# Attention, output projection and second FFN in one program, with sums divided in feature rows

### What does this kernel compute?

```python
def attn(x, Wq, bq, Wk, bk, Wv, bv, Wo, bo):     # 32 heads of 8, 8 key/value heads, causal
    q, k, v = x @ Wq + bq, x @ Wk + bk, x @ Wv + bv
    q, k = rope(q), rope(k)
    p = softmax(mask(q @ k.T / sqrt(8)))
    return (p @ v) @ Wo + bo

def ffn(x, w_gate, w_up, w_down):
    h = silu(x @ w_gate) * (x @ w_up)
    return keep_two_largest_of_four(h) @ w_down

x = x + 0.5 * ffn(layernorm(x))
x = x + attn(layernorm(x))
x = x + 0.5 * ffn(layernorm(x))
```

### What was edited?

Attention, projection and second FFN become one block. Each engine's program runs attention and then the FFN with no meeting between. The groups now go through the heads of batch 0 first, then those of batch 1 (before, the batches alternated). The sums are copied within the on-chip memory into feature rows (`num`, one row for a feature), which is the layout that the projection reads as its stationary operand, so no transposes are made. The denominators are collected (`den_rows`), inverted on VectorE, written eight times over to DRAM and read back as one row for a feature (`den`); those of the last heads are stored eight times by attention itself. GpSimd multiplies and splits. Four pairs of tiles are projected inside the last group, four in the FFN's first chunk. In both FFNs, gate's six products of a slice now precede up's six, with a signal after each.

```diff
+    def both_parts(self, dve, c):
+        dve.wait_ge(self.xt_done, c + 1)
+        for k in range(self.KT):
+            dve.tensor_copy(self.xt_hi[:, k, :], self.xt_ps[:, k, :]).then_inc(self.hi_ready, 1)
+        for k in range(self.KT):
+            self.low_parts(dve, c, k)
...
+            if blk == BLKS - 1 and j == J - 1:
...
+            else:
+                for w, ps in zip((wg, wu), gu[i]):
+                    for k in range(KT):
+                        last = normed.products(pe, c, k, [[part[:, k, blk, j, :] for part in w]], [ps[:]],
+                                               first_use=(blk == 0 and j == 0 and w is wg))
+                    last.then_inc(gate_done if w is wg else up_done, 1)
...
+                elif hidden:
+                    act.wait_ge(gate_done, (c * BLKS + blk) * J - c + j + 1)
...
+                    dve.wait_ge(up_done, (c * BLKS + blk) * J + j + 1)
                     dve.wait_ge(silu_ready, (c * BLKS + blk) * J + j + 1)
...
+class Output:
...
+    def store(self, queue, sums, g, qc, numerators=True, denominators=True):
...
+        for h in range(self.QPK):
+            rows = slice((first + h) * HD, (first + h + 1) * HD)
+            if self.direct(g) and denominators:
+                queue.dma_start(self.den[rows, k, cols], sums[qc][32 * h + HD:32 * h + 2 * HD]).then_inc(stored, 16)
+            if numerators:
+                queue.dma_start(self.num[rows, k, cols], sums[qc][32 * h:32 * h + HD]).then_inc(stored, 16)
+        if not self.direct(g):
+            row = self.den_row(b, k, qc) + first
+            queue.dma_start(self.den_rows[row:row + self.QPK], sums[qc][HD:P:32]).then_inc(stored, 16)
...
+        part = rows[:, piece * self.PIECE:(piece + 1) * self.PIECE]
+        dve.reciprocal(part, part).then_inc(self.inverted, 1)
...
+        sp.dma_start(self.inverse_rows[rows], self.den_rows[rows][:, None, :].to_broadcast([count, self.HD, self.N]))\
...
+                sp.dma_start(self.den[:, k, self.columns(b, qc)],
+                             self.inverse_rows[row:row + self.PER_K].rearrange("h d n -> (h d) n")).then_inc(self.spread_done[b], 16)
...
+    def split(self, pool, n):
...
+        pool.tensor_tensor(num, num, self.den[:, k, cols], ALU.mult).then_inc(self.quotient_ready, 1)
...
+        pool.tensor_copy(hi, num).then_inc(self.hi_ready, 1)
...
+        pool.tensor_tensor(self.at_lo[:, k, cols], num, hi.bitcast(F32), ALU.subtract).then_inc(self.lo_ready, 1)
...
+    def project(self, pe, pair):
...
+        for half in range(2):
...
+            for k in range(self.KT):
+                for at, wo in ((self.at_hi, self.wo[0]), (self.at_hi, self.wo[1]), (self.at_lo, self.wo[0])):
+                    last = pe.matmul(self.y_ps[pair % 2][:, half, :], at[:, k, rows], wo[:, k, :],
...
+    PAIR_AFTER = {1: 0, 2: 1, 5: 2, 6: 3}
+    TURN_AFTER = 7
+    INVERT = {GROUPS // 2 + 2: 0, GROUPS // 2 + 6: 1}
+    INVERT_AT = (6, 12, 18, 24)
+    SPLIT = {GROUPS // 2 + 3: (0, 1), GROUPS // 2 + 4: (2, 3), GROUPS // 2 + 6: (4, 5)}
...
+                if g == LAST and u in PAIR_AFTER:
...
+                    output.project(pe, PAIR_AFTER[u])
+                if g == LAST and u == TURN_AFTER:
+                    normed.transpose(pe, 0)
...
+        output.add(dve, 0, x_biased)
+        output.add(dve, 1, x_biased)
+        tiles_ready(dve, 0)
+        normed.statistics(dve, 0)
+        normed.normalise(dve, 0)
+        for piece in range(output.PIECES):
+            output.last_invert(dve, 0, piece)
+        output.add(dve, 2, x_biased)
+        output.last_split(dve, 0)
+        output.add(dve, 3, x_biased)
+        normed.both_parts(dve, 0)
...
+    def project(pe, blk, j):
+        pair = {(0, 0): 4, (0, 1): 5, (1, 1): 6, (1, 3): 7}.get((blk, j))
...
+    def fill(dve, blk, j):
...
+        if (blk, j) == (0, 1):
+            output.add(dve, 5, x_biased)
+            output.last_invert(dve, 1, 0)
+        if (blk, j) == (0, 2):
+            for piece in range(1, output.PIECES):
+                output.last_invert(dve, 1, piece)
+        if (blk, j) == (0, 3):
+            output.last_split(dve, 1)
...
+        run(nc, ctx, attention, ffn2)
```

More of the change, by code:

```diff
@@ L31, in make_identity, with run, _, __init__ @@
                        pattern=[[-1, P]], channel_multiplier=1).then_inc(signal, 1)
+Programs = namedtuple("Programs", "tensor scalar vector gpsimd sync")
+def run(nc, ctx, *phases):
+    block = ctx.enter_context(nc.Block())
+    @block.tensor
+    def _(pe):
+        for phase in phases:
+            phase.tensor(pe)
+    @block.scalar
+    def _(act):
+        for phase in phases:
+            phase.scalar(act)
+    @block.vector
+    def _(dve):
+        for phase in phases:
+            phase.vector(dve)
+    @block.gpsimd
+    def _(pool):
+        for phase in phases:
+            phase.gpsimd(pool)
+    @block.sync
+    def _(sp):
+        for phase in phases:
+            phase.sync(sp)
+class Region:
+    def __init__(self, nc, at):
+        self.nc, self.at = nc, at
+    def take(self, name, shape, dt, over=None):
+        if over is not None:
+            return self.nc.alloc_sbuf_tensor_at(name, shape, dt, offset=over)
+        size = 2 if dt == BF16 else 4
+        for n in shape[1:]:
+            size *= n
+        at = self.at
+        self.at += -(-size // 32) * 32
+        return self.nc.alloc_sbuf_tensor_at(name, shape, dt, offset=at)
+class Homes:
+    def __init__(self, usual, homes):
+        self.usual, self.homes = usual, homes
+    def take(self, name, shape, dt):
+        return self.homes.get(name, self.usual).take(name, shape, dt)
+def next_free(nc):
+    return -(-nc.sbuf_base // 32) * 32
+def banks(nc, groups):
+    with ExitStack() as listed:
+        return [[listed.enter_context(nc.psum_tensor(name, shape, F32)) for name, shape in group] for group in groups]
 class NormedChunks:
-    def __init__(self, nc, ctx, tag, x, ident, N, keep_all=False):
+    def __init__(self, nc, ctx, tag, x, ident, N, keep_all=False, region=None, xt_ps=None):
         self.keep_all = keep_all
@@ L48, in sb @@
         def sb(name, shape, dt):
+            if region is not None:
+                return region.take(f"{tag}_{name}", shape, dt)
             return ctx.enter_context(nc.sbuf_tensor(f"{tag}_{name}", shape, dt))
@@ L192, in ffn_phase @@
     assert BLKS == 2 and CHUNKS >= 3
[L194 to L249, removed]
@@ new lines, in sb, with pb, sem @@
+    def sb(name, shape, dt):
+        if joined:
+            return joined.region.take(f"{tag}_{name}", shape, dt)
+        return ctx.enter_context(nc.sbuf_tensor(f"{tag}_{name}", shape, dt))
+    def pb(name, shape, dt=F32):
+        return ctx.enter_context(nc.psum_tensor(f"{tag}_{name}", shape, dt))
+    def sem(name):
+        return ctx.enter_context(nc.semaphore(f"{tag}_{name}"))
+    normed = joined.normed if joined else NormedChunks(nc, ctx, tag, x, ident, N)
+    silu = sb("silu", [P, 2, N], F32)
@@ new lines, in ffn_programs @@
+    gu = joined.gu if joined else [[pb(f"{w}{i}", [P, N]) for w in ("gate", "up")] for i in range(2)]
+    y_ps = joined.y_ps if joined else pb("y_ps", [P, TPC, C])
+    gate_done = sem("gate_done")
+    up_done = sem("up_done")
+    silu_ready = sem("silu_ready")
+    h_ready = sem("h_ready")
+    abs_ready = sem("abs_ready")
+    dve_step = sem("dve_step")
+    hs_ready = sem("hs_ready")
+    hi_ready = sem("hi_ready")
+    lo_ready = sem("lo_ready")
+    hs_free = sem("hs_free")
+    y_done = sem("y_done")
@@ new lines, in ffn_programs, with before, tensor, gate_up @@
+    y_added = sem("y_added")
+    stored = sem("stored")
+    if first_loads:
+        x_loads, w_loads = first_loads
+        x_loaded = [sem(f"x_loaded{n}") for n in range(len(x_loads))]
+    def before(c, blk):
+        return (c, 0) if blk else (c - 1, 1)
+    def tensor(pe):
+        def gate_up(c, blk, j, first):
+            i = j % 2
+            if first and j == 1 and joined:
+                joined.take_bank(pe)
+            if not (first and j < 2):
+                pe.wait_ge(h_ready, (c * BLKS + blk) * J + j - 1)
+            if blk == BLKS - 1 and j == J - 1:
@@ L250, in gate_up @@
                 for k in range(KT):
                     last = normed.products(pe, c, k, [[part[:, k, blk, j, :] for part in w] for w in (wg, wu)],
[L252 to L255, removed]
+                                           [ps[:] for ps in gu[i]], first_use=False)
+                    if k == 0:
@@ L277, in stage @@
[L277 to L336, removed]
-                        high_part(*before(c, blk), j)
-            if first_loads:
-                w_loads.high_parts(act, 0)
-                w_loads.high_parts(act, 1)
@@ new lines, in gate_up, with down @@
+                last.then_inc(up_done, 1)
+            else:
[4 more added lines that the diff above has]
+                    last.then_inc(gate_done if w is wg else up_done, 1)
+        def down(c, blk, j):
+            if blk == 0 and j == 0:
```

(313 more changed lines are left out.)

1023 lines of the change are left out of this document (408 added, 615 removed).

### Where does the old version spend its time?

How to read it: one execution, slowest core, us unless ns; L and a number is a source line. 1 busy time by engine, 2 the same in 40 slices (tenths; PEclk the granted TensorE clock), 3 DMA queues, 4 the chain that set the end, 5 groups by cost and what they waited for, 6 DMA issues and landing times. The chain is left out here.

```text
span 904.3 us, 15835 instructions
## 1 busy us (share of the span) xinstructions
PE 809.4 (90%) x5199; PEld 478.8 (53%) x5248; DVE 742.4 (82%) x1929; ACT 498.2 (55%) x972; POOL 257.4 (28%) x320
## 2 busy tenths in 40 slices
PE   4999998498479999999999999999998679999985
PEld 3788887376323333333433333333332568878875
DVE  4999989777598888898888898888880475999886
ACT  6444442223217777777777777777778223543441
POOL 1152355346611221222221222221222000344250
PEclk9999999799779999999999999999999688999998
DMA  7000000236823321222221222321210210000001
GB/s 270 1 1 1 1 1 0 95 115 201 258 56 70 74 55 30 65 75 74 74 56 28 66 74 73 75 53 30 66 42 8 72 49 1 0 24 2 24 0 47
DMA packets 38977, 52.11 MB, mean 58 GB/s; under 512 B 3568, under 2 KB 29040, under 8 KB 37488
## 3 DMA queue, kind: packets, MB, share of 16 engines
q1 hardware_dynamic: 38896, 51.10, 19.9%
HBM read 22.78 MB, written 16.25 MB: 43 GB/s over the span
## 5 line engine op out<-in xcount | busy, mean ns | idle before, releaser
L1106 ACT ACTIVATE att_probs<-att_s_ps 128x512 f32<-128x512 f32 (+1 forms) x640 | 307.1, 554 | 99.2 <-PE att_s_ps L1012 84.4
L1069 DVE CUSTOM_DVE_ANT_0 att_scratch<-att_m_ps,att_causal 128x512 bf16<-128x512 f32 (+3 forms) x512 | 234.2, 486 | 30.8 <-PE att_m_ps L997 27.9
L997 PE MATMUL att_m_ps<-mk,mq 128*128 128x512 bf16 (+3 forms) x737 | 230.1, 334 | 21.7 <-PEq L519 11.3
L1012 PE MATMUL att_s_ps<-sq,sk 128*128 128x512 bf16 (+3 forms) x750 | 212.1, 328 | 7.7 <-ACT att_probs L1106 4.3
L1072 DVE TENSOR_REDUCE att_maxima<-att_m_ps 128x1 f32<-128x512 f32 x256 | 175.9, 687 | 13.1 <-PE att_m_ps L997 11.8
L1029 PE MATMUL att_o_ps<-att_probs,att_vs 128*32 128x512 f32 (+3 forms) x1536 | 156.8, 496 | 1.5 <-POOL att_probs L1175 1.1
L1175 POOL TENSOR_SCALAR_AFFINE_SELECT att_probs<-att_probs 128x512 f32<-128x512 f32 x128 | 79.3, 637 | 268.8 <-ACT att_probs L1106 268.8
L997 PEld LDWEIGHTS att_m_ps<-mk,mq 128*128 128x128 bf16 x768 | 73.0, 98 | 116.3 <-DVE att_maxima L1069 46.2
L1012 PEld LDWEIGHTS att_s_ps<-sq,sk 128*128 128x128 bf16 x768 | 71.2, 97 | 118.5 <-ACT att_probs L1106 80.2
L465 POOL TENSOR_TENSOR ffn_hs_lo<-ffn_hs,ffn_hs_hi 128x512 fp32r<-128x512 f32 x56 | 95.2, 1727 | 127.4 <-ACT ffn_hs_hi L314 127.4
L268 PE MATMUL ffn_y_ps<-wd_hi,ffn_hs_hi 128*128 128x256 f32 x256 | 74.1, 289 | 13.1 <-DVE x L400 9.4
(11 more groups left out here) (121 smaller groups left out, 1224.9 us busy)
## 6 DMA issues: line engine op xcount, KB each, us to landing
q_rows<-qkv_parts SPq DMA_DIRECT2D x24, 384.0 KB, 3.6
mq<-q_rows SPq DMA_DIRECT2D x16, 576.0 KB
sq<-mq SPq DMA_DIRECT2D x16, 576.0 KB
k_rows<-qkv_parts SPq DMA_DIRECT2D x12, 192.0 KB, 2.9
mk<-k_rows SPq DMA_DIRECT2D x16, 144.0 KB
sk<-mk SPq DMA_DIRECT2D x16, 144.0 KB
sum_tiles<-att_sums SPq DMA_DIRECT2D x128, 18.0 KB
tile_sums<-sum_tiles SPq DMA_DIRECT2D x16, 144.0 KB, 2.1
```

The lines of the kernel that those rows point to most:

```text
L997: pe.matmul(m_ps[bank][:, :n], mq[e][:, h, t * P:(t + 1) * P], mk[e][:, kc * N:kc * N + n], start=True, stop=True).then_inc(m_done, 1)
L1012: last = pe.matmul(s_ps[(u * QPK + h) % S_BANKS][:, at:at + w], sk[e][:, kb * P:(kb + 1) * P], sq[e][:, h, qc * N + q0:qc * N + q0 + w], s ...
L1069: dve.tensor_tensor_reduce(out=scratch[bank][:, :n], in0=m_ps[bank][:, :n], in1=causal[:, N - n:], scale=1.0, scalar=LOWEST, op0=ALU.add, ...
L1106: act.activation(probs[u % len(probs)][:, h, SPAN[u]], s_ps[(u * QPK + h) % S_BANKS][:, SPAN[u]], ACT.Exp, scale=SCALE).then_inc(exp_done, 1)
```

### How long did it take before?

| what | us |
|---|---|
| median of 3 runs (lowest to highest) | 908.99 (906.46 to 909.53) |
| the profiled execution, its own time | 906.08 |
| span of that execution in the trace | 904.3 |
| TensorE matmul busy in the span | 809.4 |
| VectorE busy | 742.4 |
| ScalarE busy | 498.2 |
| GpSimd busy | 257.4 |

### What was predicted before the run?

The prediction took the kernel, where the change acts, to be bound by order, not by an engine. From 909 us it removed 44.5, added 11.5 given back and took off 2 for Silu: 874 us, range 860 to 889.

### Did it help?

The edit saved 3.3% of the run time.

The changed kernel takes 877.77 us (median of 4 runs, 876.64 to 878.94), the kernel before on the same chip 908.29 us. The ratio is 0.9667, with a 95% interval of 0.9643 to 0.969: 30.5 us are gone. The span of the profiled execution went from 904.3 to 876.5 us, 27.8 us less.

What follows compares the result with a forecast made beforehand.

Steps and rivals of the forecast that it cites:

- the gap between attention and the second FFN: Between attention's end and the second FFN's first gate product: about 42 us of round trip, transposes, divisions, projections and normalisation removed.
- the clock: At the second FFN's start: first products at 0.43 us apiece instead of 0.23, some 2.5 us, removed.
- Silu's order: In both FFNs: Silu's earlier start shortens a chain, but TensorE is nearly full, so it brings 2 us.
- Projection pairs in the last group: In the last attention group: four pairs of tiles are only partly hidden beside busy ScalarE and TensorE, costing 3 us.
- Reciprocals in attention's full groups: In attention's full groups: eight reciprocals of 128 columns, about 10 us of VectorE, of which 1.5 us counted as seen.
- The four pairs in the FFN's first chunk: At the second FFN's start: four pairs of tiles, 48 products of about 0.12 us, cost 6 us.
- The other side: In attention: inverses' DRAM trip and small stores delay each of 16 groups by 3 us, about 922 us; slower: 0.03.
- handover: Between attention and the second FFN: the handover itself was counted as a cost of 1 us.

### Why was the prediction right?

874 us were forecast, with a range of 860 to 889, and 877.77 were measured. The forecast's sum was: take away the gap between attention and the second FFN, and pay for what moves elsewhere. A group is a key head and a batch of attention, and a pair is two tiles of the projection, 12 products.

**The main cause.** In the kernel before, 40.7 us lay between the end of attention's last group and the second FFN's first gate product; in the changed kernel the two follow one another without a pause. The forecast took 42 us for this. Two runs show what closed it. With the new way of the sums but all of the projection kept behind attention and ahead of the FFN, the kernel took 893.84 us and the gap was 28.1 us. With half of the projection put into attention's last group, it took 888.04 us and the gap was 15.8 us. With the other half inside the FFN's first chunk, which is the change, it takes 877.77 us and there is no gap. So of about 30 us some 13 come with the shorter way (no trip through DRAM behind attention, no transposes of the sums; the clock below, Silu's order and the cost in attention's groups are in this part, and no run separates them) and 16 from the overlap. These 16 hold 6.3 us in which, with all of the projection behind attention, TensorE waited while VectorE normalised the first chunk; another order there might save some of it. The FFN's gate products cover 8.1 us in which, with half of the projection behind attention, TensorE stood waiting for the last sums to land and be divided.

**The clock.** The forecast counted 2.5 us for gate products at 0.43 instead of 0.23 us, which before ran right behind the gap. The windows around their start at 745.78 us in the kernel before show the clock in the column behind GpSimd's, 0.50, the lower level of 1.2 GHz:

```profile
740.00:745.00 5.00, 1.87 (x8) 1.54 (x8) 2.45 (x11) 0.00 (x0) 1.27 (x2) 0.55 0.02 5
745.00:750.00 5.00, 4.31 (x11) 3.35 (x11) 1.29 (x2) 2.37 (x3) 0.00 (x0) 0.50 0.00 0
```

Ahead of them TensorE had been busy for 1.87 of five microseconds. The first twelve FFN products took 5.3 us there (745.78 to 751.11). In the changed kernel the first six gate products take 1.59 us and the six up products 1.38, together 2.4 us less, and the granted clock is 1.00 (2.4 GHz) from 690 us through the FFN's start, with TensorE busy for 8.75 us of the ten from 690 us and for all of the ten from 715 us. The products no longer start at the lower clock, and the 2.5 us were right.

**Projection pairs in the last group: the term that was sized wrong most.** The forecast called them partly hidden and counted 3 us. The last group grew by 6.1 us (21.0 to 27.1), while the four pairs take 4 x 1.62 = 6.5 us and the first chunk's transposes, which now stand in it too, 1.02 us. With pairs and transposes moved behind attention it went back to 21.1 us. So 7.5 us of products cost 6.1. The difference is about a wait of 1.1 us that TensorE had near the group's end in the kernel before, for the mask that GpSimd puts on the exponentials, and that in the changed kernel's list of waits is gone:

```profile
PE att_o_ps L1029 <- POOL att_probs L1175: 1.1, 1, 1.1
```

In the changed kernel the transposes stand just ahead of these last value products. TensorE's 8.48 of 10 us and ScalarE's 8.92 in that group had been read as room for the pairs. The changed kernel's chain shows why they find hardly any: each row is released by the one above it or follows it on its engine, a score product lets an exponential go and the reverse, and a pair pushes all that follows.

```profile
706.55 0.39 PE att_s_ps L1295
706.94 1.00 PE att_o_ps L1311 x8
707.94 1.63 PE out_y_ps L1086 x12
709.57 0.14 PE att_s_ps L1295
...
709.79 0.39 ACT att_probs L1402
```

**Reciprocals in attention's full groups.** The forecast counted 10 us of VectorE for eight of them and 1.5 us of time. They took 0.94 us each, 7.5 us, so their length was overestimated and their cost underestimated: groups 1 to 14 took 4.3 us more. Groups of 27.2 us became 28.3 and 29.2 where the reciprocals of the collected denominators run, and those two hold 3.1 of the 4.3. The windows of the same stretch, of the kernel before and of the changed kernel, show how little room VectorE had. Before:

```profile
506.00:536.00 30.00, 29.53 (x215) 11.15 (x217) 26.75 (x92) 22.96 (x49) 6.23 (x12) 1.00 0.22 56
```

After:

```profile
506.00:536.00 30.00, 29.01 (x207) 10.62 (x212) 28.60 (x94) 22.65 (x48) 6.24 (x12) 1.00 0.25 64
```

VectorE is busy 28.60 of 30 us there, 3.8 of them in four reciprocals; the 26.75 us from before and these 3.8 are more than the stretch has. That the reciprocals and no other part of these groups cost the time is read from these rows and not shown: no run left them out, and the order of the groups changed as well.

**The four pairs in the FFN's first chunk.** The forecast counted 6 us. The second FFN, from its first gate product to the end of the span, takes 158.4 us with them and 153.1 us (890.7 - 737.6) with all pairs moved ahead of it: 5.3 us for 4 x 1.43 = 5.7 us of products. That was right.

**Silu's order.** The forecast gave it 2 us. Alone in the kernel before it brought 2 us (904.95 against 906.97); undone in the changed kernel it showed no difference (877.9 against 877.77), but a wait at the end of an FFN that differs by 2 to 3 us between executions (the last section) could hide one of this size. At most it is a small part of the outcome.

**The other side.** The forecast's way to a slower kernel was that the inverses' trip through DRAM and the small stores hold up attention's groups by 3 us each, to 922 us. The 14 groups grew by 4.3 us in all. The trip was there (the store of the inverses took 4.4 us from issue to landing late in attention, the reads 2.8), but no group waited for it.

Together: 3 + 6 + 1.5 + 1 = 11.5 us had been set against the gain; the last group's 6.1, the FFN's 5.3, the groups' 4.3 and a handover of 0 make 15.7. That these 4.2 us are about the distance between 874 and 877.77 is partly luck, as other terms were off too. The gap gave 40.7 us and not 42. Without the pairs the second FFN took 5.4 us less than before (153.1 against 158.5), where 2.5 for the clock and 2 for Silu in both FFNs had been counted. And group 0 ended 2.7 us later, for which the forecast had no term. In the two profiled executions all of this makes 27.7 us; the medians differ by 30.5, and the forecast had 35. The mechanism was right; agreement to a few microseconds is no finer than the executions themselves.

### What carries over to other kernels?

An interval between two phases in which the engines wait for one chain can go whole when the next phase's first products don't depend on the last results: let those run beside the chain that is still open, and don't only make that chain shorter. Here the shorter chain alone left 28.1 of 40.7 us. Work put into a stretch in which two engines release each other by turns can be paid nearly in full, although neither engine is full: here 7.5 us of products cost 6.1. Size it by its own duration, and look for a wait that it fills, or for a stretch whose chain runs elsewhere. An engine at nine tenths of its time takes in only part of another four microseconds: here groups with 3.8 us of reciprocals grew by 1.1 and 2.0 us.

### What did the runs show of the hardware that was not expected?

VectorE and GpSimd slow one another, and which of them pays differs between executions of the same instructions. At the end of the first FFN VectorE makes `ffn_hs` and GpSimd `ffn_hs_lo`, and both instructions read two operands from the on-chip memory. The rows give shortest, median and longest duration in ns. Kernel before:

```profile
L394 DVE SCALAR_TENSOR_TENSOR ffn_hs<-ffn_rank,ffn_h x4: 685/686/689, 143.7 to 146.1; 128x512 f32<-128x512 bf16 x4
...
L465 POOL TENSOR_TENSOR ffn_hs_lo<-ffn_hs,ffn_hs_hi x2: 3516/4225/4934, 145.3 to 150.2; 128x512 fp32r<-128x512 f32 x2
```

Kernel after:

```profile
L492 DVE SCALAR_TENSOR_TENSOR ffn_hs<-ffn_rank,ffn_h x4: 680/1222/1790, 142.8 to 146.3; 128x512 f32<-128x512 bf16 x4
...
L568 POOL TENSOR_TENSOR ffn_hs_lo<-ffn_hs,ffn_hs_hi x4: 1488/1716/2242, 144.4 to 149.2; 128x512 fp32r<-128x512 f32 x4
```

Before, VectorE kept its 0.69 us and GpSimd's took up to 4.9; after, GpSimd's took 1.5 to 2.2 and VectorE's up to 1.8. The Trainium skill, "SBUF — State Buffer", section "Who interferes with whom", says that a VectorE instruction with two SBUF inputs contends with a GpSimd instruction that reads SBUF, and that issue order decides which of the two is blocked; the rows agree that one of the two pays. What set the order they don't show: with all of the projection kept behind attention, GpSimd's first began at 144.4 us, as in the changed kernel, and took 4.9 us. In the second case VectorE reaches the add of the chunk later (152.4 us against 149.0) and TensorE waits for it 6.8 us instead of 2.6, as its waits from 140 to 170 us say; in the first case it waits another 2.0 us for `ffn_hs_lo`. Kernel before:

```profile
PE ffn_y_ps L268 <- DVE x L400: 2.6, 1, 2.6
```

Kernel after:

```profile
PE ffn_y_ps L362 <- DVE x L498: 6.8, 1, 6.8
```

The FFN's own instructions don't decide this. In the run with all of the projection behind attention, where the first FFN's code is that of the changed kernel, VectorE kept 0.69 us again, TensorE waited 2.6 us, the FFN's last add began at 164.8 us instead of 167.5, and attention's first product came at 244.4 us instead of 247.2. With Silu's order undone in the changed kernel, both ways occur in one execution: the first FFN ended the dearer way (GpSimd's took 1.5 to 2.2 us), the second the cheaper way (GpSimd's took up to 4.9 us). That is why the 1.9 us by which attention began later in the changed kernel's profile are not put down to the change. Whether a kernel always falls the same way, one profile of each can't tell; if it doesn't, this is part of why runs of one kernel lie some us apart.
